# Routing of a mixture of experts: gate choice moved later, two weight splits handed to GpSimd, coefficient rows stored in one transfer

### Which function is being tuned?

```python
def _L1_ffn_ref(x, gate_w, w11, w33, w22, sw1, sw2, sw3):   # E=32, INTER=128, G=8, TOPK_G=4, TOPK=6
    scores = jax.nn.sigmoid(xf @ gate_w.T)                    # xf: 1024 tokens x 256
    gs = scores.reshape(-1, G, E // G)
    _, gidx = jax.lax.top_k(gs.max(axis=-1), TOPK_G)          # 4 groups of 8
    masked = jnp.where(gmask[:, :, None], gs, -jnp.inf).reshape(-1, E)
    _, idx = jax.lax.top_k(masked, TOPK)                      # 6 experts
    w = w / jnp.sum(w, axis=-1, keepdims=True) * ROUTE_SCALE
    c = jnp.zeros((T, E), xf.dtype).at[jnp.arange(T)[:, None], idx].add(w)
    g = jnp.einsum('td,eid->tei', xf, w11)
    u = jnp.einsum('td,eid->tei', xf, w33)
    y = jnp.einsum('tei,te,edi->td', jax.nn.silu(g) * u, c, w22)
    shared = jax.nn.silu(xf @ sw1.T) * (xf @ sw3.T) @ sw2.T
    return (y + shared).reshape(x.shape)
```

### Which lines change?

The choice of groups and experts for tiles 0 to 3 comes one step later on VectorE, tiles 4 to 7 choose their groups together, and the gates of tiles 0 to 5 are turned and read together. The weights of the second pair are split by GpSimd in `head()` rather than by ScalarE and VectorE. A block of coefficients is stored by one transfer into a layout of four pieces, so that each row is loaded as four pieces of 512 bytes per partition instead of one of 2 KB. The loads of the third pair's weights stand behind the first coefficient rows on the sync queue.

```diff
-        c_rows = nc.dram_tensor("c_rows", (2, E, 512), F32, kind="Internal").ap()
+        c_rows = nc.dram_tensor("c_rows", (2, P // E, E, P), F32, kind="Internal").ap()
@@ sync
             def store_rows(a):
                 sp.wait_ge(c_turned, a + 1)
-                for q in range(P // E):
-                    sp.dma_start(c_rows[a, :, q * P:(q + 1) * P],
-                                 cT[E * q:E * q + E, 4 * a:4 * a + 4, :].rearrange("p t j -> p (t j)")).then_inc(s_row[a], 16)
-                sp.wait_ge(s_row[a], 16 * P // E)
+                sp.dma_start(c_rows[a].rearrange("q e n -> (q e) n"),
+                             cT[:, 4 * a:4 * a + 4, :].rearrange("p t j -> p (t j)")).then_inc(s_row[a], 16)
+                sp.wait_ge(s_row[a], 16)
             def load_row(i, w):
                 e, a = w % 2, w // 2
-                sp.dma_start(cb[:, e, a * 512:(a + 1) * 512],
-                             c_rows[a, bass.ds(2 * i + e - NSH, 1), :].rearrange("e n -> (e n)").partition_broadcast(P)).then_inc(s_cb[w], 16)
+                sp.dma_start(cb[:, e, a * 512:(a + 1) * 512].rearrange("p (q n) -> p q n", n=P),
+                             c_rows[a, :, bass.ds(2 * i + e - NSH, 1), :].rearrange("q e n -> q (e n)").partition_broadcast(P)).then_inc(s_cb[w], 16)
...
             load_expert(1, 3, 2)
-            load_expert(0, 4, 3)
-            load_expert(1, 5, 4)
             sp.wait_ge(s1_done, 2 * UB * B)
             store_rows(0)
             load_row(1, 0)
             load_row(1, 1)
+            load_expert(0, 4, 3)
+            load_expert(1, 5, 4)
             store_rows(1)
@@ gpsimd, at its end
+            pool.wait_ge(o1_done, UB * B)
+            pool.wait_ge(ln_done, 4 * T)
+            split_expert(1, 0, 2)
+            split_expert(1, 1, 3)
@@ scalar
                 def gate_exps(part, n):
                     act.wait_ge(gate_done, part + 1)
-                    if part:
-                        act.wait_ge(gate_turned, 1)
...
             last_hi(7)
-            expert_hi(1, 0, 2, False)
             high(1, 1, True)
...
-            expert_hi(1, 1, 3, False)
@@ tensor
-                pe.wait_ge(gate_read, 2)
                 turn_last(6)
+                pe.wait_ge(gate_read, 1)
                 up1(1, 1, 1, 2, True)
...
                         gate(6, 4 * P, 2 * P)
-                        turn_gates(0, 4, 6, 2 * P)
...
-                        turn_gates(4, 6, 3, 0)
+                        turn_gates(0, 6, 3, 0)
@@ vector, in the last batch of attention
                         variances(6, 7)
-                        read_gates(4, 6, 2, 3, 0)
-                    if j == 6 and side == 1:
-                        v.wait_ge(gate_exp, 2)
-                        read_gates(0, 4, 1, 6, 2 * P)
-                        choose_groups(0, 4)
+                        read_gates(0, 6, 1, 3, 0)
                     if j == 7 and side == 1:
                         v.wait_ge(rstd_ready, 5)
                         normalise(6, 7)
-                        choose_experts(0, 4)
+                        choose_groups(0, 4)
@@ vector, first pair
+            multiply(0, 0)
             last_rest(6)
-            multiply(0, 0)
...
             act_rest(1, 1)
-            expert_rest(1, 0, 2)
-            choose_groups(4, 6)
+            choose_experts(0, 4)
             multiply(2, 0)
-            read_gates(6, 8, 3, 7, L)
+            read_gates(6, 8, 2, 7, L)
             act_rest(2, 0)
-            choose_groups(6, 8)
+            choose_groups(4, 8)
             multiply(3, 1)
-            expert_rest(1, 1, 3)
             act_rest(3, 1)
             choose_experts(4, 8)
```

More of the change, by code:

```diff
@@ L738, in last_hi @@
                                      ACT.Copy).then_inc(lnT_hi, 1)
[L740 to L744, removed]
             silu(0, 0)
+            high(0, 0, True)
             last_hi(6)
             silu(1, 1)
-            high(0, 0, True)
             last_hi(7)
-            expert_hi(1, 0, 2, False)
             high(1, 1, True)
@@ L754, in _, with expert_hi @@
             nc.scalar.activation(gx[1][:, 256:512], ps[0:E, 7, 0:L], ACT.Exp, scale=-1.0).then_inc(gate_exp, 1)
-            silu(2, 0)
-            high(2, 0, False)
-            expert_hi(1, 1, 3, False)
-            silu(3, 1)
-            high(3, 1, False)
+            for n in (2, 3):
+                silu(n, n % 2)
+                high(n, n % 2, False)
+            def expert_hi(i, e, r):
+                act.wait_ge(s_exp[e], 16 * (i + 1))
+                act.wait_ge(y_done, 4 * i - 5 + e)
+                nc.scalar.activation(ring[r][0][:, 0, :], W[:, e, :], ACT.Copy).then_inc(wx_hi, 1)
             def pair_of_experts(i, r):
@@ L965, in head @@
                 up1(1, 3, 3)
-                pe.wait_ge(gate_read, 3)
+                pe.wait_ge(gate_read, 2)
                 down1(0, 2, 2, start=True)
@@ L1587, in expert_rest @@
                 v.wait_ge(w_split, x)
-                v.wait_ge(wx_hi, x - 1)
+                v.wait_ge(wx_hi, x - 3)
                 rest(cut(ring[r], every, 0, every), W[:, e, :]).then_inc(w_split, 1)
```

### What does the profiler show before the change?

The page is one execution under the profiler, slowest core; times in us unless marked ns, Lnnn a source line. Parts: engine busy times, 40 slices in busy tenths (PEclk is TensorE's granted clock), DMA queues, the critical chain, the costliest instruction groups (busy, mean ns, idle before and its releaser), DMA issues.

```text
span 875.4 us, 12007 instructions
## 1 busy us (share of the span) xinstructions
PE 748.1 (85%) x3761; PEld 587.4 (67%) x3764; DVE 605.1 (69%) x1128; ACT 415.9 (48%) x817; POOL 311.2 (36%) x356
## 2 busy tenths in 40 slices
PE   2705547489989999899998999988999999999997
PEld 2503323367767777667777687766888888888886
DVE  4896963666696677966688688776566566666665
ACT  1203333256755667556675566553333433334332
POOL 3054202565594557946568375530000000000000
PEclk9865858699999999999999999998999999999999
DMA  7413000000000000000000100003333343343321
GB/s 262 151 48 96 1 0 24 1 0 2 1 0 1 13 0 0 0 12 0 0 0 0 36 1 1 19 19 106 111 120 106 110 125 101 110 126 107 102 90 49
DMA packets 25117, 44.90 MB, mean 51 GB/s; under 512 B 2752, under 2 KB 9728, under 8 KB 24832
## 3 DMA queue, kind: packets, MB, share of 16 engines
q1 hardware_dynamic: 23552, 43.98, 15.8%
q10 hardware_dynamic: 1536, 0.56, 0.2%
HBM read 43.35 MB, written 1.18 MB: 51 GB/s over the span
## 4 chain that ended last, share of the span: by engine, by line
PE 65%; DVE 21%; issue 4%; ACT 4%; DMA 2%; SPq 2%; POOL 1%; DVEq 0%; ACTq 0%
PE ps L788 14%; PE ps L790 13%; PE ps L789 13%; PE ps L940 4%; PE ps L942 3%; PE ps L941 3%; PE ps L1002 3%; PE ps L1014 3%; PE ps L1072 3%; DVE nmx L1410 3%; DVE paT_lo L1320 2%; PE ps L1048 2%; DMA w2f<-in_w2T 1%; DVE qf L1487 1%; DVE XN L1202 1%
## 5 line engine op out<-in xcount | busy, mean ns | idle before, releaser
L788 PE MATMUL ps<-lnT_hi,W_hi 128*128 128x512 f32 x272 | 106.6, 392 | 0.0
L789 PE MATMUL ps<-lnT_lo,W_hi 128*128 128x512 f32 x272 | 106.3, 391 | 0.0
L790 PE MATMUL ps<-lnT_hi,W_lo 128*128 128x512 f32 x272 | 106.3, 391 | 0.0
L524 POOL TENSOR_TENSOR pa<-pa,rin 128x384 f32<-128x384 f32 (+1 forms) x64 | 62.6, 978 | 120.0 <-DVE rin L1428 120.0
L732 ACT ACTIVATE aT_hi<-aT 128x512 fp32r<-128x512 f32 x68 | 43.0, 632 | 112.6 <-DVE aT L1353 112.6
L619 ACT ACTIVATE paT_hi<-ps 128x512 fp32r<-128x512 f32 x112 | 62.8, 598 | 67.2 <-PE ps L1072 67.0
L625 ACT ACTIVATE pa<-ps,nbq,qsc 128x384 f32<-128x384 f32 (+1 forms) x128 | 91.9, 730 | 5.3 <-DVE nbq L1417 5.3
L1320 DVE TENSOR_TENSOR paT_lo<-ps,paT_hi 128x512 fp32r<-128x512 f32 x112 | 73.3, 679 | 17.2 <-ACT paT_hi L619 17.1
L1320 DVE TENSOR_TENSOR aT_lo<-aT,aT_hi 128x512 fp32r<-128x512 f32 x68 | 47.1, 693 | 47.2 <-ACT aT_hi L732 47.2
L1596 DVE TENSOR_TENSOR hT<-hT,cb 128x512 f32<-128x512 f32 x64 | 44.3, 692 | 46.6 <-ACT hT L726 40.6
L1410 DVE TENSOR_REDUCE nmx<-ps 128x2 f32<-128x768 f32 (+1 forms) x64 | 69.2, 1082 | 1.8 <-PE ps L1063 1.6
(11 more groups left out here) (239 smaller groups left out, 1868.7 us busy)
## 6 DMA issues: line engine op xcount, KB each, us to landing
cb<-c_rows SPq DMA_DIRECT2D x64, 256.0 KB, 3.5
kst<-in_experts SPq DMA_DIRECT2D x34, 384.0 KB, 3.0
stag<-in_wq SPq DMA_DIRECT2D x2, 1024.0 KB, 8.5
stag<-in_wo SPq DMA_DIRECT2D x2, 1024.0 KB, 5.5
X<-in_x SPq DMA_DIRECT2D x4, 256.0 KB, 4.9
ctxT<-in_ctxT_in SPq DMA_DIRECT2D x1, 1024.0 KB, 12.5
ctx_sb<-in_ctx_in SPq DMA_DIRECT2D x1, 1024.0 KB, 15.4
ctB<-in_ctxT_in SPq DMA_DIRECT2D x4, 256.0 KB, 2.6
```

The costliest lines, as they stand in the source:

```text
L524: nc.gpsimd.tensor_tensor(pa[:, s, i, 0:n], pa[:, s, i, 0:n], rin[:, s, i:i + 1].to_broadcast([P, n]), ALU.mult).then_inc(pn_done, 1)
L788: mm(out, lhs[0], rhs[0], start=start, stop=False)
L789: mm(out, lhs[0], rhs[1], start=False, stop=False)
L790: return mm(out, lhs[1], rhs[0], start=False, stop=stop)
```

### What were the times without the change?

| what | value |
|---|---|
| time of the profiled execution / its span | 877.44 us / 875.4 us |
| mean granted clock | 0.939 |
| TensorE matmul busy | 748.1 us (85%) |
| VectorE busy | 605.1 us (69%) |
| ScalarE busy | 415.9 us (48%) |
| GpSimd busy | 311.2 us (36%) |
| spacing of matmuls in the experts' stage, most of the time | 0.23 us |
| VectorE from one half to the one four later (619.89, 636.21) | 16.32 us |
| coefficient loads `cb<-c_rows` | 64 of 256 KB, 3.5 us to landing |

### What did the forecast say?

TensorE was taken to bound the experts' stage, its first two pairs waiting for routing. An earlier second pair (5.2 us) plus the clock (2.6) gave 7.8, from 876.7 to about 869; predicted 869.2, 8 in 10 between 866.0 and 873.0.

### What happened to the run time?

New time over old: 1.0059, so slower.

The kernel after takes 881.4 us (median of 4 runs, 880.26 to 882.61) against 876.19 us before: ratio 1.0059, 95% interval 1.004 to 1.008. It is slower by 5.2 us, where 869.2 was forecast.

What follows compares the result with a forecast made beforehand.

Steps and rivals of the forecast that it cites:

- Small packets are still hidden: Loop of pairs: four-piece row loads, 2048 packets at 94 ns, cost 12 us per pair of 16.3 us, still hidden.
- From release to use 7.2 us, as before: First coefficients, second pair: turned near 591, they should be there by 598 even at the old 7.2 us.
- The 2.8 us gained before the first pair: VectorE up to the last residual addition: 1.8 us from gates and groups ahead of paT_lo, 1.0 us from choosing experts later.
- VectorE is free for the second pair at 601.5: Start of second pair: VectorE becomes the limit, with the 3.6 us choice inside the first pair; free 5.2 us earlier.
- The queue's wait for W_lo holds the second pair back: Sync queue before the second pair: a weight load released by W_lo at 598.50 delays coefficients, first multiplication at 606.71.
- the forecast gain of 7.5 us: Whole kernel: the predicted fall from 876.7 us to 869.2 us.
- the forecast 2.6 us: Second pair on TensorE: 13 matmuls spared the lower clock, 0.20 us each.
- The clock should hold: TensorE in the second pair: with hardly a gap the clock stays up, worth 2.6 us; if it falls, 871.5 us.
- The other side: Loop pairs: small packets at some 125 ns make fifteen pairs DMA-bound, about 890 us; chance of slower 0.05.

### Why was the prediction wrong?

The main cause of the slowdown is the layout of the coefficient rows: a row loaded in four pieces of 512 bytes per partition lands after 8.8 us at the median instead of 3.5, and what is issued behind such loads on the sync queue lands late too, just where the second pair of experts waits for coefficients and for the next weights. With rows put back in one piece and all else as changed, the kernel took 871.7 us instead of 881.4 (0.9938 of before, against 1.0059). With the four-piece layout alone put into the old kernel it took 882.63 us instead of 877.59. The cause is shown from both sides. How much it costs depends on the order: with the four-piece rows kept and only the third pair's weight loads put back ahead of the first rows, the kernel took 875.65 us (0.9979). There those weights landed 2.8 and 3.0 us after their issue, where behind the rows they took 14.6 and 15.0.

- **"Small packets are still hidden" failed, and it is the step that decided.** The forecast priced a packet at the old average of 94 ns of engine time, found 12 us per pair of 16.3 us, and called the loads hidden. As a statement on the loop that was safe: 884 matmuls in 200 us before and after, DMA share 0.36 and 0.50. But it was a sum of engine time, and what counted was the time of one load. Two such loads alone in flight ran for 5 us at about 45 GB/s with the engines 10 to 30% busy; a load with nothing issued just before it but a finished store took 8.04 us, where the old kernel's took 3.19. The second pair has no slack for this. There the third pair's weights, which VectorE had to split before the multiplication by coefficients of that pair's half 1 (of halves 0 to 3), landed 14.6 and 15.0 us after their issue and left TensorE idle for 4.66 us; a store landed 8.21 us after its issue behind such loads, and the row load after it took 7.58. With whole rows the same weights took 5.1 and 5.6 us.
- **"From release to use 7.2 us, as before" failed for the same reason.** It was used for the first block of coefficients only, forecast to be there by 598. Its first row load was issued at 596.16 and landed 7.7 us later, near 603.9. That was just in time, because VectorE was late too: the first multiplication, at 604.59, waited for VectorE and not for a transfer. The second block was not followed at all. From its choice (604.67) to its use (620.60) it took 15.9 us, and the third of the four halves of the second pair started 4.9 us later than before (620.60 instead of 615.72). With rows in one piece that half starts at 610.94.
- **The 2.8 us gained before the first pair were right.** 1.8 us at the probabilities (574.41 to 572.63) plus 1.0 at the choice were forecast; the last residual addition moved from 584.45 to 581.66.
- **"VectorE is free for the second pair at 601.5" was 3.1 us too early:** it was 604.59. The choice of experts for tiles 0 to 3 was taken at its old 3.6 us; it took 6.7 (587.85 to 594.53), since two of its operations took 1.82 and 1.50 us instead of 0.17 and 0.29, each ending with a weight split of GpSimd. With the splits held back behind that choice they took 0.17 and 0.29 again. The Trainium skill's page "SBUF — State Buffer", section "Who interferes with whom", says that VectorE and GpSimd share a pair of SBUF ports as an exclusive lock, that VectorE needs it for tensor_scalar in its two-port modes and for operations with two SBUF inputs, and that, for the two-port modes, whoever issues first keeps it for the whole instruction while the other is blocked. The trace agrees in time: the first operation is a tensor_scalar, though no row shows its mode, the second has two SBUF inputs, and both end within 0.15 us of a split. The price in time could not be measured: with rows in one piece, holding the splits back gave 871.59 us instead of 871.7, and the first multiplication came at 603.49 instead of 604.44. The splits then met another operation (aT_lo, 1.76 us instead of 0.69). That is still 2.0 us later than 601.5, so the stretching is only a part of the 3.1 us; what made up the rest stays open.
- **"The queue's wait for W_lo holds the second pair back" was right, and worth more than all the rest.** The forecast said that the coefficients were stored late because the sync queue stood behind a weight load, and that load behind VectorE's writing of the low part of the second pair's weights. In the old kernel with only the two weight loads moved behind the first row loads, the time was 871.59 us instead of 876.48. Moving the routing, giving splits to GpSimd and storing a block at once added nothing measurable to that: the whole change with rows in one piece had 0.9938, this one 0.9946. So with whole rows the forecast gain of 7.5 us would have been not far off (877.59 to 871.7, 5.9 us), but partly by luck: the first multiplication came 2.3 us sooner than before and not 5.2, the clock gave about the forecast 2.6 us (from the first to the third multiplication by coefficients 6.5 us instead of 9.0), and the other parts of the change were not needed for it.
- **"The clock should hold" failed in the kernel after and held where its condition was met.** Windows of the kernel after, of 612 to 620 us, show TensorE idle and then at a granted clock of 0.58 on average:

```profile
612.00:616.00 4.00, 0.00 (x0) 0.00 (x0) 2.54 (x4) 2.07 (x4) 0.00 (x0) 1.00 0.30 39
616.00:620.00 4.00, 3.55 (x9) 2.77 (x10) 0.40 (x1) 0.15 (x1) 0.00 (x0) 0.58 0.40 57
```

  It stood idle for 4.66 us before the `down1` of half 1 at 616.45, which waited through VectorE and ScalarE for the late weights, and the next matmuls are spaced 0.43 us instead of 0.23, the 1.2 GHz level; before the change the same fall followed an idle time of 3.64 us. In the kernel with whole rows the same eight microseconds show a granted clock of 1.00 and no gap:

```profile
612.00:616.00 4.00, 4.00 (x20) 3.30 (x18) 2.95 (x5) 1.97 (x3) 0.00 (x0) 1.00 0.28 109
616.00:620.00 4.00, 4.00 (x19) 3.34 (x18) 1.99 (x4) 1.23 (x2) 0.00 (x0) 1.00 0.72 229
```

- **The other side was named with the wrong mechanism.** The loss was foreseen as a loop bound by DMA, at 890 us; it was a matter of landing times at one place, at 881.4. The 5% given to any slowdown were too few for a change that cuts every row load into pieces of a quarter the size.

What stays open: why four pieces take so long to land while the engines are mostly idle. Packets per microsecond differed less than their sizes: 84 of 512 bytes (396 in 4.7 us with two four-piece loads alone in flight), 63 of 1 KB (188 in 3.0 us of the kernel with two pieces) and 80 mostly of 2 KB (200 in 2.5 us of the kernel with whole rows). But right after the first of these stretches 392 packets went in 1.6 us, so this is no fixed limit, and no run shows which part of the path sets it.

### What carries over to other kernels?

Price a change of a transfer's shape by the time that one transfer needs to land, and follow every consumer that has no slack; engine share of the queue says nothing about that. A transfer behind others on one queue can land late because of them, so look at what is issued in the microseconds before it: the order of two weight loads was worth 4.9 us to the old kernel when they moved behind whole rows, as much as the whole reshuffle of work, while with four-piece rows the same order was the worse one (1.0059 against 0.9979 with the weights ahead of the rows). Before giving work to GpSimd, look at what VectorE does meanwhile.

### What did the runs show of the hardware?

- A load of 256 KB, one row broadcast to 128 partitions, lands after 3.6 us at the median in pieces of 2 KB, 4.7 in pieces of 1 KB and 8.8 in pieces of 512 bytes. The engine time per packet fell meanwhile: in 650 to 850 us from 0.355 x 16 x 200 / 10368 = 110 ns to 0.499 x 16 x 200 / 29725 = 54 ns (shares and packets of the queue in that window).
- Two loads of expert weights (384 KB each) issued ahead of the rows landed 2.8 and 3.0 us after their issue, and 14.6 and 15.0 us behind two four-piece row loads; behind two whole-row loads it was 5.1 and 5.6.
- Whole rows reached up to 377 GB/s in a slice of 0.125 us; two four-piece loads alone held about 45 for 5 us. The Trainium skill's page "DMA: Bandwidth & Descriptors", section "Specifications", gives 512 bytes and more as enough for line rate. For these broadcast loads the measurement says otherwise, and it decides.
- A VectorE operation of 0.17 us took 1.82 beside a split of GpSimd, and that split's operation (W_lo) got longer as well: 2.29 us where 1.84 is its usual time.
